# Four instead of five tiles of each chunk picked by matmul in the passes over kept matrices of a GNN kernel

## The chip, the cores and the metric

The kernel runs on one core of one Trainium2 chip. The metric is the device time of one execution in microseconds (us). Engines are called PE (TensorE; PEld are its weight loads), DVE (VectorE), ACT (ScalarE), POOL (GpSimd) and SP (SyncE).

## What is computed

A graph network of four pre-normed residual layers on 12500 nodes with 16 features and 412500 directed edges, sorted by destination. The change touches the last layer alone:

```python
w = (gelu(gelu(edge_attr @ kW1 + kb1) @ kW2 + kb2) @ kW3 + kb3).reshape(-1, 16, 16)
for i in range(4):
    msg = jnp.einsum('ei,eio->eo', nodes[src], w)
    agg = segment_sum(msg, dst, num_segments=n) * inv_deg
    nodes = gelu(agg + nodes @ root_W[i] + root_b[i])
```

Each edge has a 16x16 matrix of its own. The first of the four steps makes the matrices and keeps them in DRAM; the other three read them back.

## The kernel before

Edges lie as 128 partitions by 3240 tiles of one column each. A chunk is C = 12 tiles, so a pass over all edges is 270 chunks (`CHUNKS`). `edge_pass` builds six such passes by its `kind`: one `weighted`, one `relational`, one `kernel_net` and three `kernel_kept` (the second layer's pass is another function's). Between passes a function `settle` closes the node step. Every pass needs the source node's row for each of its edges, and has two ways to get it.

**Gather.** The first J0 = C - X tiles of a chunk are fetched by POOL: one indirect DMA of 128 rows per tile (L772), each followed by a memset of a scratch tile `rest` (L775), which spaces the gathers. At a chunk's start POOL waits for the chunk's indices `idx`, which DVE copies three chunks ahead (`next_idx`, L1098), and for the last chunk's memsets. The rows land in `got`, a ring of four chunks. In `kernel_kept` ACT copies them into a PSUM bank `rows_p` (`rows_over`, L983), as the last thing it does for a chunk.

**Pick.** The last X tiles are read from a copy of the node table in SBUF. ACT makes one-hot matrices `place_hot` from broadcast places (`hot_rows`, L995, 13 instructions of X*128 columns a chunk, in two halves of 6 and 7). PE multiplies them with the table's three bf16 parts (`in_place_sums`, L790): 12 blocks by 3 parts and one more, 37 weight tiles, each over XH groups of XC columns, as a PSUM bank holds 512 columns. DVE masks the result (`pick`, L1107, X*128 columns), and PE folds it to rows (`in_row_sums`, L805, X products). PE and ACT do this two chunks ahead.

In `kernel_kept` DVE then, for each chunk (`kept_chunk`), multiplies the kept matrices `w_in` of the J0 gathered tiles with `rows_p` (L1171), runs `pick` for the next chunk, copies the indices, multiplies the X picked tiles with `in_row` (L1179), reduces the two products (L1184, L1186) and scans (L1129). ACT copies the scanned sums out (L975). SP loads `w_in` in three groups of four tiles (L690), two chunks ahead, after a wait on `w_used`, which counts both products of every chunk; it is 2k once both products of chunk k-2, the buffer's last user, are done, and 2k-1 when the gathered one is.

With X = 5, XH is 2 and XC is 320: 74 matmuls of 320 columns a chunk. The passes `weighted` and `relational` run with X = 4: 37 matmuls of 512 columns, and 8 gathers a chunk. `kernel_net` runs with X = 0 and 12 gathers.

Each engine's program is an ordered stream; the loops take four chunks per turn (`rounds`, RING = 4).

Of the kernel before, what the change touches and what calls it, by code (L numbers as in the profile page):

```python
# [27 lines left out]
ACT = mybir.ActivationFunctionType  # L28
AX = mybir.AxisListType.X

# [7 lines left out]
G = 4  # L38
GROUPS = C // G
# [77 lines left out]
def build(nc, a, out):  # L117
    with ExitStack() as ctx:
# [85 lines left out]
        layernorm(nc, SB)  # L204
        store_table(nc, h, table16)
        edge_pass(nc, a, SB, "weighted", table16)
        node_slots(nc, SB)
        settle(nc, a, SB, sums16, D, "weighted", table16)
# [8 lines left out]
        relation_rows(nc, SB)  # L217
        store_table(nc, rows, table32)
        edge_pass(nc, a, SB, "relational", table32)
        settle(nc, a, SB, sums32, 2 * D, "relational", table16)  # L220
        for depth in range(DEPTH):
            edge_pass(nc, a, SB, "kernel_kept" if depth else "kernel_net", table16)
            settle(nc, a, SB, sums16, D, "kernel", table16 if depth < DEPTH - 1 else None, depth)
# [344 lines left out]
def edge_pass(nc, a, SB, kind, table):  # L568

    W = 32 if kind == "relational" else 16  # L570
    F = 32 if kind == "relational" else 16
    X = {"weighted": 4, "relational": 4, "kernel_net": 0, "kernel_kept": 5}[kind]
    FW = D + 1 if kind == "relational" else D
    fold = SB["fold_rel"] if kind == "relational" else SB["fold"]
    XH = -(-X // 4)
    XC = X * P // max(XH, 1)
    J0 = C - X
    AHEAD = 1 if kind == "relational" else 2
    XE = X * P
    EARLY = RING - 1  # L580
# [5 lines left out]
    with ExitStack() as ctx:  # L586
        def sb(name, shape, dt=F32):
            return ctx.enter_context(nc.sbuf_tensor(unique(nc, name), shape, dt))
# [11 lines left out]
        outb = sb("outb", [P, HALVES, C, F])  # L600
        if X:
            tparts = sb("tparts", [P, PIECES, KT, P], BF16)
# [47 lines left out]
        with phase(nc, *names) as (block, *sems):  # L650
# [6 lines left out]
            w_made, w_used, dve_step, out_made = S["w_made"], S["w_used"], S["dve_step"], S["out_made"]  # L657

            @block.sync
            def _(sp):  # L660
# [12 lines left out]
                def load(k, r, q, at):  # L673

                    i, b = q * (RING // HALVES) + r // HALVES, r % HALVES
                    first = at is not None and at < HALVES
                    if not first:
                        if kind in ("relational", "kernel_net"):
                            sp.wait_ge(attr_used[b], i)
                    if kind == "relational":  # L680
                        sp.dma_start(attr[:, b, :], a["edge_attr_16"][:, bass.ts(k, C * D)]).then_inc(attr_in[b], 16)
                        sp.dma_start(types[:, b, :], SB["type_row"][bass.ts(k, CE)].partition_broadcast(RELS)).then_inc(attr_in[b], 16)
                    if kind == "kernel_net":
                        sp.dma_start(attr[:, b, :], a["edge_attr_6"][:, bass.ts(k, CE)]).then_inc(attr_in[b], 16)
                    if kind == "kernel_kept":
                        for g in range(GROUPS):
                            if not first:

                                sp.wait_ge(w_used, k * 2 - (1 if (g + 1) * G <= J0 else 0))
                            sp.dma_start(w_in[:, b, g, :], SB["kept"][b][bass.ds(i * GROUPS + g, 1), :, :].rearrange("k p w -> (k p) w")).then_inc(w_landed[b * GROUPS + g], 16)  # L690
                    if X and (at is None or at + AHEAD < CHUNKS):

                        sp.wait_ge(S["places_hot"], k + AHEAD)
                        sp.wait_ge(S["picked_made"], k + AHEAD)
                        if at is None or at + AHEAD + 1 < CHUNKS:
                            load_places(k + AHEAD + 1, (b + AHEAD + 1) % HALVES)
                        load_ranges(k + AHEAD, (b + AHEAD) % HALVES)
                    if kind == "kernel_net" and (at is None or at >= 1):
                        keep(k - 1, 1 - b, i + b - 1)
                    if not first:  # L700
                        store(k - HALVES, b)
                    if kind == "weighted" and at is not None and at >= CHUNKS - ADDED // 2:
                        clear_added(2 * (CHUNKS - 1 - at), 2 * (CHUNKS - at))

                def clear_added(y0, y1):

                    for y in range(y0, y1):
                        sp.dma_start(SB["added"][y][0:NP_, :].rearrange("(p n t) f -> p n (t f)", p=P, t=FILL),
                                     bcast(SB["zero_b"][:, 0:2 * FILL * D].bitcast(F32), 1, NQ // FILL)).then_inc(S["added_clear"], 16)
                        sp.dma_start(SB["added"][y][NP_:NP_ + P, :], SB["zero_b"][:, 0:2 * D].bitcast(F32)).then_inc(S["added_clear"], 16)  # L710

                def keep(k, b, i):

                    for g in range(GROUPS):
                        sp.wait_ge(S["w_copied"], k * GROUPS + g + 3)
                        sp.dma_start(SB["kept"][b][bass.ds(i * GROUPS + g, 1), :, :].rearrange("k p w -> (k p) w"),
                                     wcopy[:, g, :]).then_inc(kept_out[g], 16)

                def load_places(k, b):

                    sp.dma_start(place_b[:, b, :], SB["place_row"][bass.ds(k * CE + J0 * P, XE)].partition_broadcast(P)).then_inc(place_in[b], 16)

                def load_ranges(k, b):

                    sp.dma_start(range_b[:, b, :], SB["range_row"][bass.ds(k * CE + J0 * P, XE)].partition_broadcast(P)).then_inc(range_in[b], 16)

                def store(k, b):

                    sp.wait_ge(out_made, k + 1)
                    sp.dma_start(sums_v[:, bass.ts(k, C * F)], outb[:, b, :, :].rearrange("p j f -> p (j f)")).then_inc(stored[b], 16)  # L730
# [5 lines left out]
                if X:  # L736
# [5 lines left out]
                    if AHEAD == 2:  # L742
                        sp.wait_ge(S["places_hot"], 1)
                        load_places(2, 0)
                rounds(sp, load)
                if kind == "kernel_net":
                    keep(CHUNKS - 1, 1, TURNS - 1)
# [1636 lines left out]
```

## Time and profile before

| | us |
|---|---|
| median of 3 runs (26619.54 to 26630.23) | 26623.19 |
| the profiled execution | 26623.19 |
| its span, first to last instruction | 26621.3 |
| three `kernel_kept` passes, first to last scan | 2977.4 each |

The profiled execution stands at the median of the runs, so sums made against it hold for the median too. Each row of a group of instructions gives its count, the engine's busy time, the mean of one in ns, then the idle time of the engine just before them and what ended most of it ("issue" is time in which it waited for nothing that the profile shows). In stretches where `place_hot` instructions overlap in the records, the mean of one is longer than their pitch: busy time by count is then the figure to use. The same holds for matmuls.

### The profile page before, as it was taken

The numbers are of one execution on the slowest core, as the hardware profiler recorded it, in microseconds if no ns is written. First come the engines' busy times: TensorE is split into PE (matmuls) and PEld (weight loads), VectorE is DVE, ScalarE is ACT, GpSimd is POOL, SyncE is SP. The second block draws the span as 40 slices with busy tenths as digits, with TensorE's granted clock in tenths as the row PEclk, the third lists the DMA queues.
The fourth block names the chain that finished last, engine by engine and source line by source line (L and its number), as shares of the span: only waits on it lengthen the run. The fifth ranks groups of instructions, "written<-read, shape, count | busy, mean of one in ns | idle before, by whom it ended". The sixth has DMA issues, their size and how long they took to land. (4 is left out here: it accounts for less than half of the span.)

```text
span 26621.3 us, 474838 instructions
## 1 busy us (share of the span) xinstructions
PE 23424.3 (88%) x142012; PEld 15195.3 (57%) x142012; DVE 17703.7 (67%) x29340; ACT 15729.4 (59%) x24676; POOL 21596.5 (81%) x29313
## 2 busy tenths in 40 slices
PE   7888848888888999978888888699997999979997
PEld 3444425555555666644444444477775777757775
DVE  5555538888887888864444444477776777757776
ACT  6666611111114777743333333499996999969996
POOL 7888868888886888878888888788887888778887
PEclk9999969999999999987777777799998999989998
DMA  3111125555553222223223323366665666656664
GB/s 91 34 34 34 34 54 93 93 93 93 93 93 72 75 75 75 75 64 97 95 96 97 97 95 97 101 185 185 185 186 143 186 186 186 187 143 186 186 185 144
DMA packets 2166674, 3010.92 MB, mean 113 GB/s; under 512 B 765206, under 2 KB 1652324, under 8 KB 2165028
## 3 DMA queue, kind: packets, MB, share of 16 engines
q1 hardware_dynamic: 1340898, 2829.58, 33.9%
q0 software_dynamic: 756384, 151.23, 8.3%
q10 hardware_dynamic: 69282, 28.92, 0.4%
q8 instruction: 36, 0.59, 0.0%
q14 instruction: 74, 0.61, 0.0%
HBM read 2335.47 MB, written 672.64 MB: 113 GB/s over the span
## 5 line engine op out<-in xcount | busy, mean ns | idle before, releaser
L772 POOL DMA_INDIRECT got<-table,idx x13230 | 12979.7, 981 | 3872.8 <-issue 2715.9
L790 PE MATMUL in_place<-place_hot,tparts 128*128 128x320 fp8e4 (+1 forms) x79920 | 13016.4, 323 | 1004.2 <-ACT place_hot L995 1002.5
L995 ACT ACTIVATE place_hot<-place_b,far_lanes 128x640 fp8e4<-128x640 f16 (+1 forms) x17550 | 12083.1, 768 | 13.3 <-PE in_place L790 13.3
L790 PEld LDWEIGHTS in_place<-place_hot,tparts 128*128 128x128 bf16 x79920 | 7868.7, 100 | 5569.4 <-issue 1370.1
L775 POOL MEMSET rest<- 128x256 f32 x13230 | 4390.9, 332 | 8.2
L1599 POOL DMA_INDIRECT added<-rows,add_idx x2160 | 3600.6, 1667 | 719.1 <-issue 659.2
L1171 DVE TENSOR_TENSOR prod<-w_in,rows_p 128x1792 f32<-128x1792 f32 x810 | 1637.1, 2021 | 1816.3 <-ACT rows_p L983 1807.1
L1216 DVE TENSOR_TENSOR prod<-wcopy,got 128x1024 f32<-128x1024 f32 x810 | 968.5, 1223 | 2605.0 <-DMA got<-table,idx 2320.2
L1642 PE MATMUL acc<-hot,spread 128*128 128x392 bf16 x12960 | 2541.5, 350 | 0.0
L968 ACT ACTIVATE mask<-contw 128x208 f32 (+2 forms) x1350 | 559.4, 414 | 2744.5 <-DVE run L1129 2004.0
L859 PE MATMUL wmat<-k,h 128*128 128x256 f32 x6480 | 2040.6, 445 | 0.0
L1225 DVE TENSOR_REDUCE msg<-prod 128x64 f32<-128x1024 f32 x1620 | 1968.7, 1215 | 41.4
L859 PEld LDWEIGHTS wmat<-k,h 128*128 128x128 f32 x6480 | 1506.8, 233 | 693.8 <-issue 385.4
L896 PE MATMUL h1p<-attr,k 6*128 6x512 f32 x1620 | 1086.6, 770 | 872.2 <-DMA attr<-in_edge_attr 872.2
L1642 PEld LDWEIGHTS acc<-hot,spread 128*128 128x128 bf16 x12960 | 1319.0, 106 | 867.1 <-issue 198.8
L947 ACT ACTIVATE wcopy<-wmat 128x1024 f32<-128x1024 f32 x810 | 828.7, 1023 | 1631.7 <-PE wmat L859 1591.3
L1184 DVE TENSOR_REDUCE msg<-prod 128x112 f32<-128x1792 f32 x810 | 1637.4, 2021 | 105.4
L1632 PE MATMUL msg<-w_msg,tmp 128*128 128x16 f32 x6480 | 869.4, 267 | 598.8 <-DVE tmp L1755 588.6
L805 PEld LDWEIGHTS in_row<-fold,picked 128*128 128x128 f32 x10260 | 1273.9, 192 | 78.0 <-issue 8.7
L1632 PEld LDWEIGHTS msg<-w_msg,tmp 128*128 128x128 f32 x6480 | 831.8, 198 | 841.3 <-DVE tmp L1755 822.4
L1186 DVE TENSOR_REDUCE msg<-prod 128x80 f32<-128x1280 f32 x810 | 1205.3, 1488 | 96.0
L805 PE MATMUL in_row<-fold,picked 128*128 128x16 f32 x10260 | 1221.7, 254 | 8.3 <-DVE picked L1107 8.3
(250 smaller groups left out, 22638.2 us busy)
## 6 DMA issues: line engine op xcount, KB each, us to landing
w_in<-kept SPq DMA_DIRECT2D x2430, 512.0 KB, 4.0
kept<-wcopy SPq DMA_DIRECT2D x810, 512.0 KB, 2.7
got<-table,idx POOLq DMA_INDIRECT x13230
attr<-in_edge_attr SPq DMA_DIRECT2D x270, 768.0 KB
rows<-in_src_row SPq DMA_DIRECT2D x270, 512.0 KB
sums<-outb SPq DMA_DIRECT2D x1350, 96.0 KB
place_b<-place_row SPq DMA_DIRECT2D x810, 160.0 KB, 3.2
range_b<-range_row SPq DMA_DIRECT2D x810, 160.0 KB
```

What stands on the lines that cost most here:

```text
L772: pool.indirect_dma_start(out=got[:, r, j * W:(j + 1) * W], out_offset=None, in_=table, in_offset=bass.IndirectOffsetOnAxis(ap=idx[:, r, j ...
L775: ins = pool.memset(rest[:, j * RW:(j + 1) * RW], 0.0)
L790: mm = pe.matmul(in_place[b][:, h, :], tparts[:, s, t, :], place_hot[:, b, t, h * XC:(h + 1) * XC], start=(t == 0 and s == 0), stop=(t == ...
L805: mm = pe.matmul(in_row[b][:, j * FW:(j + 1) * FW], picked[:, j * P:(j + 1) * P], fold[:, :], start=True, stop=True)
L859: mm = pe.matmul(wmat[s2][:, j * DD:(j + 1) * DD], weights[:, j * P:(j + 1) * P], moving_parts[0], start=False, stop=True, skip_group_chec ...
L995: ins = act.activation(place_hot[:, b, t, :], place_b[:, b, :], ACT.Abs_reciprocal_sqrt, bias=SB["far_lanes"][:, t:t + 1], scale=HOT_SLOPE ...
L1171: dve.tensor_tensor(prod_v[:, 0:near, :, :], w_v[:, 0:near, :, :], bcast(rows_p[b].rearrange("p (j f) -> p j f", f=W), 2, D), ALU.mult).th ...
L1184: c.step(dve.tensor_reduce(message_columns(b, 0, near), prod_v[:, 0:near, :, :], AX, ALU.add))
L1225: c.step(dve.tensor_reduce(message_columns(b, g * G, G), prod[:, s2, :].rearrange("p (j o i) -> p j o i", j=G, o=D), AX, ALU.add))
L1599: pool.indirect_dma_start(out=SB["added"][y], out_offset=bass.IndirectOffsetOnAxis(ap=add_idx[:, b, y:y + 1], axis=0), in_=add_rows[:, b, ...
L1632: mm = pe.matmul(msg[:, t * D:(t + 1) * D], outer[:, (b * GROUPS + g) % 2, j * P:(j + 1) * P], SB["w_msg"][:, :], start=True, stop=True)
L1642: mm = pe.matmul(acc[c][:, 0:RCOLS], spread[:, b, j, s, :], hot[:, b, j, c * RCOLS:(c + 1) * RCOLS], start=False, stop=False, skip_group_c ...
```

## The change

X of the kept passes goes from 5 to 4. The wait ahead of each load of `w_in` is written by the group's number instead of by J0.

```diff
-    X = {"weighted": 4, "relational": 4, "kernel_net": 0, "kernel_kept": 5}[kind]
+    X = {"weighted": 4, "relational": 4, "kernel_net": 0, "kernel_kept": 4}[kind]
...
-                                sp.wait_ge(w_used, k * 2 - (1 if (g + 1) * G <= J0 else 0))
+                                sp.wait_ge(w_used, k * 2 - (1 if g < GROUPS - 1 else 0))
```

From X follow J0 (7 to 8), XH (2 to 1), XC (320 to 512) and the widths of `place_hot`, `picked`, `rest`, `place_b`, `range_b`, `rows_p` and `in_row`.

## Rows read from the trace of the kernel before

**Rows 1.** The page: busy time, share of the span and instructions of each engine.
```profile
PE 23424.3 (88%) x142012; PEld 15195.3 (57%) x142012; DVE 17703.7 (67%) x29340; ACT 15729.4 (59%) x24676; POOL 21596.5 (81%) x29313
```
**Rows 2.** Busy time in a weighted stretch, then in a kept stretch; columns in its head.
```profile
core 0: us, PE busy (x) PEld busy (x) DVE busy (x) ACT busy (x) POOL busy (x), PEclk, DMA share, GB/s
300.00:3300.00 3000.00, 2520.67 (x13694) 1283.11 (x13695) 1527.41 (x7211) 2075.53 (x3608) 2508.37 (x3851) 0.91 0.17 34
...
17300.00:20000.00 2700.00, 2700.00 (x20469) 2023.50 (x20468) 2072.87 (x1950) 2477.95 (x3899) 2178.59 (x3411) 1.00 0.63 186
```
**Rows 3.** The scan's line in three passes: weighted, relational, first kept; first and last start.
```profile
L1129 DVE TENSOR_TENSOR_SCAN run<-mask,msg x270: 590/591/593, 154.4 to 3471.4; 128x208 f32<-128x208 f32 x135
...
L1129 DVE TENSOR_TENSOR_SCAN run<-mask,msg x270: 1023/1024/1027, 8281.8 to 11734.0; 128x416 f32<-128x416 f32 x135
...
L1129 DVE TENSOR_TENSOR_SCAN run<-mask,msg x270: 590/592/655, 17165.3 to 20142.7; 128x208 f32<-128x208 f32 x135
```
**Rows 4.** Groups of instructions in the kept stretch 17300 to 20000.
```profile
L772 POOL DMA_INDIRECT got<-table,idx x1706 | 1624.1, 952 | 520.5 <-issue 294.6 <-DVE idx L1098 218.1 <-POOL rest L775 7.7
L775 POOL MEMSET rest<- 128x256 f32 x1705 | 558.0, 327 | 1.1
...
L1171 DVE TENSOR_TENSOR prod<-w_in,rows_p 128x1792 f32<-128x1792 f32 x244 | 493.2, 2021 | 552.0 <-ACT rows_p L983 552.0
...
L995 ACT ACTIVATE place_hot<-place_b,far_lanes 128x640 fp8e4<-128x640 f16 x3167 | 2316.0, 811 | 0.0
...
L983 ACT ACTIVATE rows_p<-got 128x112 f32<-128x112 f32 x244 | 59.9, 245 | 0.0
...
L790 PE MATMUL in_place<-place_hot,tparts 128*128 128x320 fp8e4 x18029 | 2488.1, 299 | 0.0
L805 PE MATMUL in_row<-fold,picked 128*128 128x16 f32 x2440 | 289.0, 254 | 0.0
```
**Rows 5.** Groups of instructions in the weighted stretch 300 to 3300.
```profile
L772 POOL DMA_INDIRECT got<-table,idx x1926 | 1864.5, 968 | 490.6 <-issue 490.6
L775 POOL MEMSET rest<- 128x256 f32 x1925 | 648.1, 337 | 1.2
...
L995 ACT ACTIVATE place_hot<-place_b,far_lanes 128x512 fp8e4<-128x512 f16 x3127 | 1952.7, 704 | 0.0
...
L790 PE MATMUL in_place<-place_hot,tparts 128*128 128x512 fp8e4 x8894 | 2193.9, 411 | 469.0 <-ACT place_hot L995 468.3
```
**Rows 6.** POOL in order of time, near the end of the first kept pass.
```profile
20097.58 0.95 POOL L772 DMA_INDIRECT got<-table,idx  x1 [1.13 <-DVE idx L1098]
...
20100.45 0.95 POOL L772 DMA_INDIRECT got<-table,idx  x1 [1.60 <-issue]
20101.89 0.95 POOL L772 DMA_INDIRECT got<-table,idx  x1 [0.17 <-issue]
```
**Rows 7.** All engines in order of time, a chunk's edge in the weighted pass.
```profile
1499.00 0.95 POOL L772 DMA_INDIRECT got<-table,idx  x1 [0.17 <-issue]
1499.53 10.54 PE L790 MATMUL in_place<-place_hot,tparts 128*128 128x512 fp8e4 x37 [3.12 <-ACT place_hot L995]
...
1501.05 0.95 POOL L772 DMA_INDIRECT got<-table,idx  x1 [0.77 <-issue]
1501.55 0.47 DVE L1155 TENSOR_TENSOR msg<-got,weights 128x192 f32<-128x192 f32 x1 [5.89 <-DMA got<-table,idx]
```
**Rows 8.** The start of the first kept pass in order of time.
```profile
17139.60 18.45 PE L790 MATMUL in_place<-place_hot,tparts 128*128 128x320 fp8e4 x130
...
17160.98 0.95 POOL L772 DMA_INDIRECT got<-table,idx  x1 [11.81 <-DVE idx L1098]
```
**Rows 9.** The end of the first kept pass in order of time.
```profile
20135.58 2.00 DVE L1171 TENSOR_TENSOR prod<-w_in,rows_p 128x1792 f32<-128x1792 f32 x1
...
20142.67 0.59 DVE L1129 TENSOR_TENSOR_SCAN run<-mask,msg 128x208 f32<-128x208 f32 x1
```
**Rows 10.** DMA issues of the kept stretch: KB each and us to landing.
```profile
w_in<-kept SPq DMA_DIRECT2D x729, 512.0 KB, 4.0
```

## Prediction

> **What bounds the kernel now.** I read the page first for the engines' shares, then the busy times by stretch, because the shares are means over stages. On the page PE leads with 88% and POOL has 81% [rows 1]. In a stretch of a kept pass PE is busy all of the time, 2700.0 of 2700 us, at a granted clock of 1.00; ACT has 2478 and POOL 2179 [rows 2]. So the three passes that the change touches look bound by PE, with ACT close behind, and the change takes work from both. The question is what POOL does with one more gather.
>
> The scan's line gives the pace: 269 intervals in 2977.4 us are 11.07 us a chunk in the kept pass, 3317.0 us or 12.33 in the weighted pass, 3452.2 us or 12.83 in the relational one [rows 3]. The last two run with X = 4 and 8 gathers a chunk, what the kept passes will run with, and both are slower than the kept pass is with 7.
>
> Then POOL's own rows. A gather takes 952 ns, its memset 327 ns [rows 4]; between them and the next gather lie 0.17 us in which the engine waits for nothing [rows 6]. That is 1.44 us from gather to gather, 8% more than the busy time tells. At a chunk's edge POOL takes more: in the weighted pass 0.77 us with no engine named, 2.05 us from the last gather of a chunk to the first of the next [rows 7]. And now and then a gather starts after 1.60 us instead of 0.17 [rows 6]. POOL's floor for 7 gathers is therefore 6 x 1.44 + 2.05 = 10.7 us, and it has only 0.4 us of a chunk's 11.07 to spare; the wait at its edge, put down to `idx` of DVE, is 1.13 us [rows 6], of which 0.77 are its own.
>
> Is the weighted pass really paced by POOL? All its idle time there, 490.6 us over 1926 gathers, has no releaser [rows 5], while DVE sits idle 5.89 us for the gather's landing and PE 3.12 us for ACT [rows 7]. Everyone waits, POOL does not. (1864.5 + 648.1 + 490.6 + 1.2) / 1926 = 1.560 us a gather, 12.48 us a chunk, which is the pass's pace but for its ends.
>
> **The change, part by part.**
>
> *PE, less.* 74 matmuls of 320 columns become 37 of 512. Now a chunk has 2488.1 / 18029 x 74 = 10.21 us of them and 289.0 / 2440 x 10 = 1.18 of `in_row` [rows 4], the sum a little over the pace as records overlap. At the same rate by column 18,944 instead of 23,680 columns take 8.17 us, with 0.95 of `in_row` 9.1: 2.0 us less.
>
> *ACT, less.* 13 `place_hot` instructions take 2316.0 / 3167 x 13 = 9.51 us [rows 4]; at 512 columns 1952.7 / 3127 x 13 = 8.12 [rows 5]: 1.4 us less. `rows_over` grows from 112 to 128 columns, 245 ns to perhaps 260.
>
> *DVE, moved.* The gathered product goes from 1792 to 2048 elements, the picked one from 1280 to 1024, and so do the reduces: 3072 before and after. At 2021 ns for 1792 [rows 4] 0.29 us go from one to the other, four times, and cancel. `pick` is shorter. DVE now waits 552.0 us over 244 chunks, 2.3 a chunk, for `rows_p` [rows 4], so nothing of this shows.
>
> *POOL, more.* One gather and memset more a chunk. Its chunk is then 8 times (0.952 + 0.327) busy, 7 x 0.17 and 0.77 of idle, 12.19 us, and the odd long start. What that one costs comes from the weighted stretch: 490.6 / 1926 = 0.255 us of idle a gather instead of (7 x 0.17 + 0.77) / 8 = 0.245, 0.08 us a chunk. Sum: 8 x (0.952 + 0.327 + 0.255) = **12.27 us a chunk**. The lower bound, without odd starts and with the shorter pitch of the rows in order of time, is 7 x 1.44 + 2.05 = 12.13. The upper ones are the 12.48 of the weighted pass and 12.83 of the relational one. What lifts the weighted pass is that a gather there takes 968 ns instead of 952 and a memset 337 instead of 327 [rows 4, 5], beside bf16 work of DVE that the kept passes have not; their DVE work stays fp32 products and reduces, beside which the rows of 952 and 327 were measured. I take those. The Trainium skill (SBUF — State Buffer, SBUF: two separate sides) says that DVE and GpSimd share a port pair, held for a whole instruction by DVE operations in a two-port mode, which keeps GpSimd from writing descriptors. The longer gathers beside bf16 work agree; were kept DVE work to block in the same way, the pace would be 12.48.
>
> *Does the pace of POOL get through?* DVE copies the indices three chunks ahead. From a chunk's indices to those of three chunks on lie 12.2 us of gathers, landing, a product of 2.3, `pick` and the copy, about 19 us; over three chunks that is 6.3 a chunk, so no loop through DVE is longer than POOL itself. PE's 9.1 and ACT's 8.12 + 0.26 + 0.9 (mask, copy out) = 9.3 lie below 12.27. What is late next is `rows_over`: ACT will wait for the landing, and DVE behind it.
>
> *The wait on `w_used`.* With 8 gathered tiles the groups 0 and 1 lie wholly in the gathered product, so the old condition would give the same numbers: the edit itself costs nothing. Against before, group 1 waits for one product less. Cover: SP loads two chunks ahead, a landing takes 4.0 us [rows 10] against a chunk of 11 to 12. Queued behind it on SP are the places and the stores; with the cover gone it would cost up to the product's 1.2 us a chunk, on DVE, which has over 3 to spare. `place_b` and `range_b` shrink by a fifth. The extra gather's own 128 rows of 64 bytes are 8 KB beside 1.5 MB of `w_in`. Zero, all of them.
>
> **The sum.** POOL does chunks 0 to 2 while the pass opens, and starts chunk 3 at 17160.98, when its indices are there [rows 8]. From then 267 chunks x 12.27 = 3276.1 us. The last gather starts 2.05 before that ends; its rows are used 2.55 us after its start (1499.00 to 1501.55 [rows 7]), and 0.3 for `rows_over` comes on top; then DVE's last chunk as now, 20135.58 to 20143.26, 7.68 us [rows 9]. Together 3284.6 us. Now it is 20143.26 - 17160.98 = 2982.3. So +302.3 us a pass. The opening gets shorter: its `in_place` sums, 18.45 us for 130 of 148 matmuls [rows 8], lose a fifth, so chunk 3 starts some 4 us earlier (0 to 5). +298 a pass, **+895 for three**: 26623.19 + 895 = **27518 us**. Each 0.1 us of the pace is 80 us of the total. `settle` and the other passes are untouched.
>
> **Rivals.**
>
> *The heavier pace of the weighted or relational pass* (collisions with DVE's copies). Place: gathers of 1.1 us where DVE copies indices. At 12.48 +56 us a pass, 27686 us; at 12.83 27967. For it: both passes with 8 gathers show it. Against: kept gathers are 952 ns beside the same fp32 work.
>
> *POOL is not the limit (faster).* Its gaps of 0.17 and 0.77 could be hidden time that vanishes when it is pressed; then 8 x 1.279 = 10.23 us a chunk, 267 x 10.23 + 8.5 = 2740 a pass, 242 less, with the opening 246 less: 25885 us. It decides if POOL's pace for 8 falls under 11.1. The Trainium skill (Perfetto Trace Analysis, Identifying the Most-Contended Engine) takes the engine with the highest occupancy as the one to relieve, and counts occupancy as a fair measure for GpSimd; by that POOL at 81% of the kept stretch goes to 92% and PE, the fullest, gets relief, so the change would win. Against: in the weighted stretch POOL is pressed and its gaps stand, at 2508 busy of 3000 us, 84%.
>
> *The chunk's edge alone is hidden.* 0.6 us less: 11.67 a chunk, 27038 us, slower still. The weighted edge of 0.77 speaks against it.
>
> *PE's clock falls.* PE will wait some 3 us in each chunk. In the weighted pass, with the same gaps, the granted clock is 0.91 [rows 2] and one chunk's 37 matmuls take 10.54 us instead of 8.17 [rows 7]; with `in_row` 11.5 is still under 12.27, so it costs nothing. Only if the lower level held throughout would 16.3 + 1.9 us set the pace, over 31000 us in all. The Trainium skill (TensorE: Matmul & The Clock Gate, HAM oscillation — how this bites in real kernels) warns of bursts that each start on a low clock after a wait; the 0.91 agrees, but it lies in PE's slack here.
>
> *The change does nothing to the time.* That needs POOL at 11.07 for 8 gathers, 1.38 each; no row has a gather and memset under 1.44.
>
> **Chances.** Pace 12.1 to 12.36, the forecast: 0.80. Heavier pace: 0.13. Edge hidden: 0.02. Clock: 0.01. Faster: 0.025. No change: 0.015. The forecast's own terms give 27406 (12.13) to 27590 (12.36); I reach to 27700 for the weighted pace and to 27390 for an opening that gives more. A difference under 0.2%, 53 us, is what a measurement of this kernel can't tell from none. Slower holds 0.96.
>
> **What the profile after would show.** Scans of a kept pass from first to last some 3276 us, 12.2 to 12.3 a chunk. POOL's gathers in kept stretches with 952 ns, no idle put down to `idx`, edges of 0.77; DVE and ACT idle before `rows_over`, on the landing of `got`; PE busy near 75%, its clock a little under 1. If POOL still waits for `idx` at the edges, the bound was elsewhere and the forecast is wrong; if gathers take 1.1 us, the heavier pace is right.

## The result and the profile after

| | us |
|---|---|
| before, median of 4 runs (26614.6 to 26630.2) | 26621.36 |
| after, median of 4 runs (27533.3 to 27577.4) | 27553.15 |
| after / before | 1.0349, 95% interval 1.0335 to 1.0364 |
| span of the profiled execution after (before) | 27543.6 (26621.3) |

The change makes the kernel 3.5% slower, 932 us; the forecast was 27518 us, 895 us more than before. First the page after, busy time by engine, to set beside [rows 1]: PE and ACT have lost 924 and 1029 us of work, POOL has gained 1073.

```profile
PE 22500.5 (82%) x110422; PEld 12380.9 (45%) x110422; DVE 17653.1 (64%) x29340; ACT 14700.1 (53%) x24676; POOL 22669.1 (82%) x30933
```

The scan's line in the weighted pass stands where it stood, and in the kept passes it has become slower. In the first of them 269 intervals take 3294.2 us, 12.25 a chunk, where [rows 3] gave 11.07; in the other two it is 12.22 and 12.23.

```profile
L1129 DVE TENSOR_TENSOR_SCAN run<-mask,msg x270: 591/592/593, 17162.3 to 20456.5; 128x208 f32<-128x208 f32 x135
```

Busy time in the kept stretch, to set beside [rows 2] (PE, PEld, DVE, ACT, POOL, then PE's granted clock, DMA share, GB/s): PE, which was busy throughout, now works 81% of it at a clock of 0.90; POOL's share has gone from 81% to 83% and no further.

```profile
17300.00:20000.00 2700.00, 2184.96 (x9874) 1061.50 (x9873) 1842.45 (x1753) 1949.84 (x3504) 2247.13 (x3507) 0.90 0.53 162
```

The groups of that stretch, to set beside [rows 4]:

```profile
L790 PE MATMUL in_place<-place_hot,tparts 128*128 128x512 fp8e4 x8122 | 2012.8, 412 | 514.9 <-ACT place_hot L995 483.4 <-issue 31.5
...
L772 POOL DMA_INDIRECT got<-table,idx x1754 | 1676.9, 956 | 451.9 <-issue 451.9
...
L775 POOL MEMSET rest<- 128x256 f32 x1753 | 574.6, 328 | 1.0
...
L1171 DVE TENSOR_TENSOR prod<-w_in,rows_p 128x2048 f32<-128x2048 f32 x219 | 501.0, 2288 | 789.3 <-issue 443.4 <-ACT rows_p L983 345.9
...
L983 ACT ACTIVATE rows_p<-got 128x128 f32<-128x128 f32 x219 | 61.6, 281 | 724.2 <-DMA got<-table,idx 708.0 <-issue 16.2
```

The line to look for is the gather's idle time: `DVE idx`, 218.1 us before, is gone. POOL waits for nobody; PE waits for ACT, ACT for the gathered rows, and DVE for ACT's copy of them, though for 443.4 us of DVE's wait the profile names nobody. (1676.9 + 574.6 + 451.9 + 1.0) / 1754 = 1.542 us a gather, 12.33 us a chunk, is POOL's own pace. The scans gave 12.25 because POOL is already in chunk 3 when the first of them starts, so that 267 of its chunks and not 269 lie between the first and the last. POOL in order of time shows the edge of a chunk as it was in the weighted pass [rows 7], 2.05 us from gather to gather; why the second takes 1.17 us comes below:

```profile
25005.44 0.95 POOL L772 DMA_INDIRECT got<-table,idx  x1 [0.16 <-issue]
...
25007.49 1.17 POOL L772 DMA_INDIRECT got<-table,idx  x1 [0.78 <-issue]
```

### The profile page after: what moved, and what is told of

Read it like the earlier page. It is cut to its first block and busy times, and to the rows that moved or that the text cites. A ratio compares the mean times of both kernels' runs of the same rounds, so it can differ in the third digit from the quotient of the medians.

```text
span 27543.6 us, 413278 instructions
## 1 busy us (share of the span) xinstructions
PE 22500.5 (82%) x110422; PEld 12380.9 (45%) x110422; DVE 17653.1 (64%) x29340; ACT 14700.1 (53%) x24676; POOL 22669.1 (82%) x30933
## 5 line engine op out<-in xcount | busy, mean ns | idle before, releaser
L772 POOL DMA_INDIRECT got<-table,idx x14040 | 13761.8, 980 | 3764.0 <-issue 3473.8
L790 PE MATMUL in_place<-place_hot,tparts 128*128 128x512 fp8e4 x49950 | 12164.8, 405 | 2750.4 <-ACT place_hot L995 2462.5
L995 ACT ACTIVATE place_hot<-place_b,far_lanes 128x512 fp8e4<-128x512 f16 x17550 | 10959.8, 704 | 12.3 <-PE in_place L790 11.3
L790 PEld LDWEIGHTS in_place<-place_hot,tparts 128*128 128x128 bf16 x49950 | 5076.0, 103 | 9118.6 <-issue 4170.7
L775 POOL MEMSET rest<- 128x256 f32 x14040 | 4686.2, 334 | 8.3
L1171 DVE TENSOR_TENSOR prod<-w_in,rows_p 128x2048 f32<-128x2048 f32 x810 | 1853.1, 2288 | 2837.4 <-issue 1522.9
L1184 DVE TENSOR_REDUCE msg<-prod 128x128 f32<-128x2048 f32 x810 | 1853.2, 2288 | 105.4
L983 ACT ACTIVATE rows_p<-got 128x128 f32<-128x128 f32 x810 | 227.2, 281 | 2640.6 <-DMA got<-table,idx 2594.7
L805 PEld LDWEIGHTS in_row<-fold,picked 128*128 128x128 f32 x8640 | 1136.7, 192 | 186.0 <-issue 19.3
L865 PE MATMUL wmat<-wrel,onehot 90*128 90x256 bf16 x9720 | 1196.8, 273 | 17.0 <-ACT place_hot L995 5.9
```

The costliest lines, as they stand in the source:

```text
L772: pool.indirect_dma_start(out=got[:, r, j * W:(j + 1) * W], out_offset=None, in_=table, in_offset=bass.IndirectOffsetOnAxis(ap=idx[:, r, j ...
L775: ins = pool.memset(rest[:, j * RW:(j + 1) * RW], 0.0)
L790: mm = pe.matmul(in_place[b][:, h, :], tparts[:, s, t, :], place_hot[:, b, t, h * XC:(h + 1) * XC], start=(t == 0 and s == 0), stop=(t == ...
L865: mm = pe.matmul(wmat[s2][:, j * DD:(j + 1) * DD], weights[:, j * P:(j + 1) * P], moving, start=(m == 0), stop=(m == len(moving_parts) - 1))
L995: ins = act.activation(place_hot[:, b, t, :], place_b[:, b, :], ACT.Abs_reciprocal_sqrt, bias=SB["far_lanes"][:, t:t + 1], scale=HOT_SLOPE ...
L1171: dve.tensor_tensor(prod_v[:, 0:near, :, :], w_v[:, 0:near, :, :], bcast(rows_p[b].rearrange("p (j f) -> p j f", f=W), 2, D), ALU.mult).th ...
```

## The experiments

Each ran beside runs of the kernel before on the same chip (medians 26608 to 26613 us), and each ratio is to those.

### The gather alone, and the rest alone

The change bundles one more gather with less work for PE and ACT. Two kernels take these apart. The first is the kernel before with the gather added (J0 stays 7):

```diff
+    GN = 8 if kind == "kernel_kept" else J0
...
-                    for j in range(J0):
+                    for j in range(GN):
```

> The kernel before (X = 5, so PE, ACT and DVE do what they did) with one more gather and memset per chunk in the kept passes, into a slot of the ring that nobody reads. Theory (POOL's issue sets the pace): a chunk of about 12.3 us as in the changed kernel, 27500 to 27600 us in all, although PE and ACT have been relieved of nothing. Rival (the changed kernel is slow because of its wider matmuls, its lower PE clock or its later rows, not because of the gather): close to 26620 us.

Measured: 27548.15 us (27536.8 to 27574.8), ratio 1.0352 (1.0335 to 1.0370), what the whole change costs. PE with its 74 matmuls of 320 columns stops being busy throughout, and the gather's idle time is the same as after:

```profile
L791 PE MATMUL in_place<-place_hot,tparts 128*128 128x320 fp8e4 x16199 | 2312.1, 305 | 177.3 <-ACT place_hot L996 176.9
L773 POOL DMA_INDIRECT got<-table,idx x1749 | 1678.1, 959 | 449.5 <-issue 449.2 <-DVE idx L1099 0.3
```

The second is the changed kernel with one gather fewer. It leaves out the source rows of tile 7 and clears their slot of the ring once a pass:

```diff
+    GN = 7 if kind == "kernel_kept" else J0
...
-                    for j in range(J0):
+                    for j in range(GN):
...
+                    dve.memset(got[:, :, GN * W:J0 * W], 0.0).then_inc(S["run_cleared"], 1)
```

> The changed kernel (X = 4) that leaves out the eighth gather and its memset in each chunk of the kept passes: tile 7 of each chunk is computed with zeros for its source rows. Theory: POOL's floor falls back to 6 x 1.44 + 2.05 and 0.1 to 0.15 for long starts, 10.8 to 10.85 us a chunk; PE and ACT lie under 9.5, so the pace is 10.8, and the whole some 26420 us, faster than before by 0.7%. Rival (width, clock or landing): stays near 27550. Rival (PE or ACT still limit at about 11): same as before, 26620.

Measured: 26368.63 us (26366.7 to 26403.8), ratio 0.9910 (0.9894 to 0.9927). Its scans give 10.82 us a chunk, (20069.0 - 17158.6) / 269, which is POOL's floor for seven gathers, 10.7, with the odd long start:

```profile
L1132 DVE TENSOR_TENSOR_SCAN run<-mask,msg x270: 590/592/661, 17158.6 to 20069.0; 128x208 f32<-128x208 f32 x135
```

So the work taken from PE and ACT is worth at least 239 us as long as no gather pays for it. The gather alone costs 940.

### The price of a gather

If the issue of gathers sets the pace, a cheaper step between them must give time back, and only where POOL sets the pace. In the changed kernel and in the kernel before, the memset was cut for the kept passes:

```diff
-                        ins = pool.memset(rest[:, j * RW:(j + 1) * RW], 0.0)
+                        ins = pool.memset(rest[:, j * RW:j * RW + (16 if kind == "kernel_kept" else RW)], 0.0)
```

> The changed kernel with the memset behind each gather of the kept passes cut from 256 to 16 columns. Gathers of settle, which have no memset between, start every 1.25 us; those with it every 1.44. Theory (POOL's issue rate): eight gathers save 8 x 0.19 = 1.5 us, a pace of 10.8 us, 26350 us in all, faster than the kernel before. Rival (the memset spaces the gathers for a reason, as the gathers' landing or the descriptors can't keep a shorter step): the step stays at 1.44 or the pace rises, 27550 us or more.

Measured: 26337.55 us (26334.8 to 26370.6), ratio 0.9898 (0.9882 to 0.9915); 10.79 us a chunk in the first kept pass. POOL of this kernel, in the kept stretch:

```profile
L772 POOL DMA_INDIRECT got<-table,idx x1991 | 1907.3, 958 | 539.4 <-issue 536.5 <-POOL rest L775 1.8 <-ACT rows_p L983 0.7
...
L775 POOL MEMSET rest<- 128x16 f32 x1991 | 258.2, 130 | 1.3
```

The memset is down from 328 to 130 ns, the gather has not got longer, and (1907.3 + 258.2 + 539.4 + 1.3) / 1991 = 1.359 us a gather. Its eight gathers take 10.87 us, less than seven took with the long memset and their wait.

> The kernel before with the same short memset in the kept passes. Theory: POOL already waited there and PE is busy all of the time, so nothing comes of it: 11.07 us a chunk, 26620 us. Rival (POOL has a share in the pace before, too): down to 26500.

Measured: 26607.12 us (26604.0 to 26619.5), ratio 1.000 (0.9991 to 1.001). POOL's saving turned into waiting: 573.5 us for `idx` where [rows 4] had 218.1.

```profile
L772 POOL DMA_INDIRECT got<-table,idx x1707 | 1622.7, 951 | 862.3 <-DVE idx L1098 573.5 <-issue 288.8
```

### What else could have been the cause

In the kept passes after, a chunk's rows come late: in the second of them the median from a chunk's last gather to its `rows_over` is 5.8 us, where the forecast had 2.55 from the weighted pass. SP loads 1.5 MB of `w_in` for each chunk in the meantime. This kernel loads a sixteenth of it, and clears `w_in` at the start of each pass, so that the products with the rest of it are zero:

```diff
-sp.dma_start(w_in[:, b, g, :], SB["kept"][b][bass.ds(i * GROUPS + g, 1), :, :].rearrange("k p w -> (k p) w"))
+sp.dma_start(w_in[:, b, g, 0:64], SB["kept"][b][bass.ds(i * GROUPS + g, 1), :, 0:64].rearrange("k p w -> (k p) w"))
```

> The changed kernel with each load of w_in in the kept passes cut to the first 64 of 1024 columns (the rest of w_in stays zero, so most products are zero): the DMA engines lose nearly all of their other work. In the changed kernel's kept passes a chunk's rows came 5.8 to 6.9 us after its last gather started, against 2.3 where nothing else is loaded. Theory: landing delays the rows but POOL issues on regardless; rows come after some 2.5 us, DVE's waits even out, and the pace stays at 12.3 us a chunk, the whole within 0.2% of 27550 us. Rival (slow landings beside w_in set or lengthen the pace): the pace falls below 12.2, 27450 us or less.

Measured: 27514.57 us (27505.1 to 27517.6), ratio 1.0339 (1.0322 to 1.0356). The landing did fall to 2.4 us, and hardly any of the time came back: 39 us against the changed kernel's median above, 30 us against two kernels that ran beside this one and keep the full loads (27544, below). That is within the theory's 0.2% and far less than the rival's. Where the little came from can be read from the gathers. In this kernel each takes 951 ns, after it was 956:

```profile
L774 POOL DMA_INDIRECT got<-table,idx x1760 | 1673.1, 951 | 454.3 <-issue 454.3
```

and the 5 ns are all in gathers that start while DVE scans. Of the kernel after, a scan at 25019.74 and the gather that starts inside it:

```profile
25019.74 0.59 DVE L1129 TENSOR_TENSOR_SCAN run<-mask,msg 128x208 f32<-128x208 f32 x1
25019.85 1.24 POOL L772 DMA_INDIRECT got<-table,idx  x1 [0.77 <-issue]
```

In 3000 us of the second kept pass after, 85 gathers started within a scan and took 1.08 us on average (up to 1.28), the 137 in which a scan started took 0.95, as did all the rest. With the small loads DVE's work has another phase (it lies elsewhere in the chunk, as seen from POOL), and from 17300 to 20000 no gather starts within a scan.

The next kernel puts ten matmuls of zeros into PE's idle time:

```diff
+                        for n in range(10):
+                            pe.matmul(filler[:, :], SB["zero_b"][:, 0:P], SB["zero_b"][:, :], start=True, stop=True)
```

> The changed kernel with ten more matmuls of 512 columns per chunk in the kept passes, of zeros into a spare PSUM bank, in PE's idle time (2.1 us a chunk at full clock). Theory: the granted clock of the kept passes rises from 0.90 to nearly 1, and the time does not move, as PE has slack: 27550 us. Rival (PE's lower clock costs some of the 930 us): faster than 27500. Second rival (PE has no real slack for 2.1 us): slower, above 27700.

Measured: 27544.51 us (27544.2 to 27550.8), ratio 1.0350 (1.0333 to 1.0367): the granted clock rose from 0.90 to 0.99 (the column after the engines' busy times) and nothing came of it.

```profile
17300.00:20000.00 2700.00, 2438.33 (x11814) 1194.21 (x12030) 1839.24 (x1751) 1947.53 (x3500) 2247.38 (x3498) 0.99 0.52 162
```

Last, the second edit, by making it stricter for all groups:

```diff
-                                sp.wait_ge(w_used, k * 2 - (1 if g < GROUPS - 1 else 0))
+                                sp.wait_ge(w_used, k * 2)
```

> The changed kernel with the wait ahead of each load of w_in made strict: all three groups wait for both products of the chunk that used the buffer last. Theory: the loads are two chunks ahead, so the second edit is worth nothing: within 0.2% of 27550 us. Rival: SP's queue runs late and the products wait for w_in, up to 1.2 us a chunk, 28500 us.

Measured: 27544.35 us (27539.1 to 27551.5), ratio 1.0349 (1.0332 to 1.0367). Making the wait stricter costs nothing; and with 8 gathered tiles the old condition gives the same numbers as the new one.

### Cheap gathers everywhere

The changed kernel with the short memset in all passes:

```diff
-                        ins = pool.memset(rest[:, j * RW:(j + 1) * RW], 0.0)
+                        ins = pool.memset(rest[:, j * RW:j * RW + 16], 0.0)
```

> The changed kernel with the memset behind each gather cut to 16 columns in every pass, not in the kept ones alone. If gather issue paces the weighted, relational and kernel_net passes as it does the kept ones, each loses about 0.19 us a gather: 270 x (8 + 8 + 12) x 0.19 = 1430 us below the 26340 us of the kernel with short memsets in the kept passes, so down to 24900 us; where DVE (86% busy in the relational pass) or PE (86% in kernel_net) is next, less: 25300 us. Rival (these passes are paced otherwise): 26340.

Measured: **25272.37 us** (25267.5 to 25277.5), ratio 0.9496 (0.9480 to 0.9511), 5% faster than before and the fastest version of this study. By pass, from the first scan to the last: weighted 2877.0 us instead of 3317.0, relational 3437.6 instead of 3452.2, kept 2897.1 instead of 2977.4; `kernel_net` has gone from 18.77 to 16.46 us a chunk.

```profile
L1129 DVE TENSOR_TENSOR_SCAN run<-mask,msg x270: 591/592/658, 153.2 to 3030.2; 128x208 f32<-128x208 f32 x135
...
L1129 DVE TENSOR_TENSOR_SCAN run<-mask,msg x270: 1024/1024/1026, 7842.2 to 11279.8; 128x416 f32<-128x416 f32 x135
...
L1129 DVE TENSOR_TENSOR_SCAN run<-mask,msg x270: 591/592/665, 16080.5 to 18977.6; 128x208 f32<-128x208 f32 x135
```

The weighted pass was paced by gathers, as the forecast had it. The relational one, which runs the same eight, gave back only 15 us. In the kernel before its POOL waited for almost nobody, here from 8450 to 11450:

```profile
L772 POOL DMA_INDIRECT got<-table,idx x1872 | 1895.1, 1012 | 482.8 <-issue 442.9 <-POOL rest L775 24.7 <-DVE idx L1098 13.6
```

With 626.9 us of memsets that is 1.606 us a gather, 12.85 a chunk, as good as the pass's 12.83. With the short memset POOL waits 574.7 us of 3000 for `idx`, PE has no idle time before its matmuls, and the pace is 12.78. So two limits lay within 0.1 us of each other, POOL and another, by these rows PE (columns as in the groups above):

```profile
L790 PE MATMUL in_place<-place_hot,tparts 128*128 128x512 fp8e4 x8682 | 1989.0, 379 | 0.0
...
L772 POOL DMA_INDIRECT got<-table,idx x1879 | 1851.5, 985 | 909.6 <-DVE idx L1098 574.7 <-issue 320.1 <-POOL rest L775 14.7
```

The same edit on the kernel before, with X = 5:

> The kernel before (X = 5) with the memset behind each gather cut to 16 columns in every pass. Theory: its kept passes stay at PE's 11.07 us a chunk, while the changed kernel with the same short memsets runs them at 10.76 us; so this one should lie 3 x 269 x 0.31 = 250 us above that kernel's 25272 us, at 25520 us. With cheap gathers X = 4 is then the better choice, with dear ones X = 5. Rival (X = 4 brings nothing of its own): 25270.

Measured: 25532.59 us (25530.9 to 25543.5), ratio 0.9597 (0.9581 to 0.9613). With the same cheap gathers X = 5 lies 260 us above X = 4: the change itself, which cost 932 us in the kernel as it was, then gains 1%. The kept passes account for it: 11.07 us a chunk with X = 5, where POOL waits for `idx`, and 10.76 with X = 4.

## Why the prediction was right, and where its terms were off

**POOL as the limit: shown.** One more gather, with nothing relieved, costs all of the 3.5%; seven gathers with everything else of the change are faster than before; a cheaper gather gives back 1216 us after the change and nothing before it, where POOL waited. The rule that takes the engine of highest occupancy as the one to relieve (the Trainium skill, Perfetto Trace Analysis, Identifying the Most-Contended Engine) would have had the change win, since ACT was 92% busy in the kept stretch and POOL 81%. The forecast named PE as the fullest, by its matmuls; in that section the Trainium skill judges PE by its weight loads (and by the arithmetic done), 2023.50 us of 2700 [rows 2]. The run with the eighth gather decides against that outcome here: POOL set the pace at 83% busy, as it spends 0.17 us idle at each gather and 0.77 at each chunk's edge, and these don't shrink.

**PE and ACT below the pace: shown**, by the 10.82 us a chunk with seven gathers; what pace they would set, no run here tells, as POOL set it each time. Their busy time after the change can be read: ACT 1949.84 / 219 = 8.9 us a chunk, forecast 9.3; PE 2184.96 / 219 = 10.0 at a granted clock of 0.90, where the 9.1 of the forecast was for the full clock. With the clock at 0.99 the 37 matmuls took 8.3 us (1808.4 / 8091 x 37), forecast 8.17.

**The pace: 12.27 forecast, 12.33 measured** in the groups of the stretch. Gathers of 956 instead of 952 ns are 0.03 of it, from those that start within a scan; 0.258 us of idle a gather instead of 0.255 is another 0.02. Over 801 chunks 0.06 us is 48 us; less the 10 us of the opening, below, some 38 are left. The medians differ by 37 us more than forecast, the two profiled executions by 27, so this account closes to about 10 us.

**Gathers of 952 and not 968 ns: close, for a reason that was not the right one.** The forecast took the longer gathers of the weighted pass for a collision with DVE's bf16 work, which the kept passes lack, or with its copies of the indices. The trace of before says otherwise. From 300 to 3300, 219 of 1925 gathers started within a scan and took 1.10 us on average; the other 1706 took 0.95, also the 722 that ran beside bf16 work. One of the 219:

```profile
1502.25 0.59 DVE L1129 TENSOR_TENSOR_SCAN run<-mask,msg 128x208 f32<-128x208 f32 x1 [0.23 <-DVE msg L1155]
...
1502.48 1.12 POOL L772 DMA_INDIRECT got<-table,idx  x1 [0.17 <-issue]
```

The kept passes have the same scan. A gather met it 27 times in 1705 before and 69 times in 1754 after (17300 to 20000), against nearly once a chunk in the weighted pass. Nothing in the forecast said how often it would, so that 952 came near was in part luck. Gathers beside the copy of the indices alone took 951 ns (177 of them, second kept pass after). What the bf16 work does lengthen is the memsets: 0.35 us beside it, 0.33 elsewhere, 0.08 of the weighted pass's 12.48 us.

**The opening: 4 us forecast, 7.2 measured.** Chunk 3's first gather came 45.7 us after the pass's first (17115.31 to 17160.98). After the change it came 38.5 us after it, at 17158.39 (the row below) against 17119.94. Its wait names no engine any more: POOL itself was still at chunk 2.

```profile
17158.39 0.95 POOL L772 DMA_INDIRECT got<-table,idx  x1 [0.84 <-issue]
```

**The landing: 2.55 us forecast, right at the pass's end only**, where the last gather of the first kept pass started at 20446.67 and its rows were copied at 20449.04, 2.37 later. Within the pass it was mostly over 5, which cost no more than the 30 us above.

**The wait on `w_used` and the clock at nothing: shown** by two runs within 10 us of the changed kernel. How far the clock would fall was missed: the forecast had PE busy near 75% at a clock a little under 1, and it was 81% at 0.90.

**The heavier-pace rival** was priced from two passes. Its 12.83 us in the relational pass had a second limit next to POOL's, as the kernel with cheap gathers shows. Its rows had a sign of it: in the stretch 8450 to 11450 PE was busy 2991 of 3000 us, where the weighted pass left it 16% idle.

```profile
sum 3000.00, PE 2991.39 PEld 1843.94 DVE 2588.68 ACT 2138.84 POOL 2516.27; mean PE 2991.39 PEld 1843.94 DVE 2588.68 ACT 2138.84 POOL 2516.27
```

The range did not hang on that price; only the 12.48 of the weighted pass was within it.

## What to carry to other kernels

An engine that issues work in a fixed step can be full well before its busy time says so, here at 83%: count its step from start to start, with the gaps, times the steps of a loop turn, and compare that with the turn. When work moves from a full engine to one with room, price the room first (here 0.4 us, for a step of 1.44), and look for a pass that already runs at the new split; but check of that pass, too, who waits for nobody in it. In the relational pass two engines did, and only the run with a cheaper step told them apart. Before taking a duration over from another pass, find out what makes it longer there, gather by gather. If the receiving engine's step can be made cheaper, the same move can turn from a loss of 3.5% to a gain of 1%.

## What the runs showed of the hardware

- The length of the memset behind each gather buys nothing in any pass here: with 16 columns for 256 the step went from 1.44 to 1.26 us between most gathers, with gathers of 957 instead of 956 ns in the kept passes, and no pass became slower. No run left the memset out.
- A gather that starts while DVE scans (0.59 us, f32) takes up to 1.28 us instead of 0.95; one in which a scan starts does not, and the scan stays at 0.59 too. The Trainium skill (SBUF — State Buffer, SBUF: two separate sides) has DVE and GpSimd share a port pair, for which a DVE instruction with two SBUF inputs, as the scan is, meets a GpSimd instruction that reads SBUF, and which whoever starts first keeps for the whole instruction. The longer gathers agree with that. The scans that start within a gather do not: kept from the pair, they would wait for the gather's end, and 137 of them in the second kept pass after took 0.59 us each. No run here took the scan away, so the port as the cause is not shown.
- DVE's short copies are the ones that wait, and not the gather: in the second kept pass after, copies of `idx` that started within a gather took 0.25 us on average and up to 0.45, those that started beside neither gather nor memset 0.18.
- Gathers land later beside large loads, 5.8 us after their issue at the median against 2.4 us with a sixteenth of the loads, and POOL goes on issuing at the same step.
- Open: why the odd gather starts after 1.60 us instead of 0.17. In the kept stretch after there were 18 in 219 chunks, about 0.1 us a chunk.
